# Reordering the output-integer stage of a quantized gated feed-forward: VectorE's products and maxima in runs, six GpSimd products from two pairs of buffers

**Profile.** How to read it: one execution, slowest core, us unless ns; L and a number is a source line. 1 busy time by engine, 2 the same in 40 slices (tenths; PEclk the granted TensorE clock), 3 DMA queues, 4 the chain that set the end, 5 groups by cost and what they waited for, 6 DMA issues and landing times. The chain is left out here.

```text
span 718.1 us, 14825 instructions
## 1 busy us (share of the span) xinstructions
PE 606.7 (84%) x5185; PEld 465.2 (65%) x5185; DVE 588.3 (82%) x968; ACT 443.7 (62%) x652; POOL 161.7 (23%) x221
## 2 busy tenths in 40 slices
PE   3589999999999999999998876999998700069997
PEld 1466888988888888888887652445443300027997
DVE  6517889999999999999999975886699996996442
ACT  1425576566765666666766445445799948948771
POOL 4311232223321333113321000000133223850000
PEclk9869999999999999999999857999999955579999
DMA  6431344324442244422444102000244054501442
GB/s 194 137 52 23 31 68 68 46 38 51 66 66 39 30 64 66 66 31 37 68 60 60 60 15 89 0 1 1 92 189 174 22 216 137 180 0 39 139 143 87
DMA packets 39718, 52.83 MB, mean 74 GB/s; under 512 B 6492, under 2 KB 32284, under 8 KB 39676
## 3 DMA queue, kind: packets, MB, share of 16 engines
q1 hardware_dynamic: 38524, 51.49, 32.1%
q10 hardware_dynamic: 1152, 0.79, 0.4%
HBM read 22.74 MB, written 16.81 MB: 55 GB/s over the span
## 5 line engine op out<-in xcount | busy, mean ns | idle before, releaser
L904 ACT ACTIVATE pt<-sbr 126x504 f32<-126x504 f32 x192 | 111.8, 617 | 35.9 <-PE ps L710 20.9
L828 DVE TENSOR_REDUCE mx<-ps 126x2 f32<-126x504 f32 (+1 forms) x192 | 121.2, 672 | 14.3 <-PE ps L673 14.2
L816 DVE TENSOR_TENSOR sbr<-ps,biasT 126x504 f32<-126x504 f32 x192 | 119.6, 672 | 13.6 <-PE ps L691 13.4
L670 PE MATMUL ps<-biasN,antib 126*126 126x504 bf16 x192 | 74.6, 388 | 4.1 <-DMA k_st<-kl 4.1
L673 PE MATMUL ps<-k_st,q_st 65*126 65x252 f16 (+1 forms) x512 | 74.2, 247 | 0.0
L673 PEld LDWEIGHTS ps<-k_st,q_st 65*126 65x126 f16 x512 | 60.0, 138 | 17.7 <-issue 2.9
L1180 PE MATMUL ps<-x2t,wgT 128*128 128x504 f16 x288 | 64.8, 385 | 4.0 <-DVE x2t L1334 3.3
L1180 PE MATMUL ps<-x2t,wuT 128*128 128x504 f16 x288 | 63.0, 376 | 5.1 <-ACT raws L1556 5.1
L978 POOL TENSOR_TENSOR ve<-mv,epsc 126x2 f32<-126x2 f32 x32 | 6.2, 195 | 266.7 <-DVE mv L849 266.7
L691 PE MATMUL ps<-q_st,k_st 66*126 66x252 f16 (+1 forms) x512 | 64.8, 249 | 1.5 <-DVE sbr L816 1.1
L1509 PE MATMUL ps<-wdT,raws 128*126 128x256 f16 x480 | 63.1, 273 | 0.0
(11 more groups left out here) (202 smaller groups left out, 1430.1 us busy)
## 6 DMA issues: line engine op xcount, KB each, us to landing
up_raw<-raws SPq DMA_DIRECT2D x11, 756.0 KB, 3.2
x2t<-up_raw SPq DMA_DIRECT2D x6, 756.0 KB, 6.5
q_st<-qh SPq DMA_DIRECT2D x32, 128.0 KB, 3.8
k_st<-kh SPq DMA_DIRECT2D x32, 128.0 KB, 5.1
res<-hall SPq DMA_DIRECT2D x16, 252.0 KB
x2t<-res SPq DMA_DIRECT2D x16, 252.0 KB
out<-x2t SPq DMA_DIRECT2D x16, 252.0 KB
raws<-up_raw SPq DMA_DIRECT2D x5, 756.0 KB, 4.3
```

Source lines behind the costliest of these rows:

```text
L670: nc.tensor.matmul(dst, antib[0:TT], biasN[0:TT, heads[0]:heads[-1] + 1, N - w:N], start=True, stop=True)
L816: nc.vector.tensor_tensor(sbr[0:TT, n % 4].rearrange("p (h w) -> p h w", w=w), ps[0:TT, score_bank[name, n], 0:2 * N].rearrange("p (h w) - ...
L828: nc.vector.tensor_reduce(mx[0:TT, half, first:first + 2 * len(heads) - 1:2], ps[0:TT, score_bank[name, n], 0:2 * N].rearrange("p (h w) -> ...
L904: nc.scalar.activation(pt[0:TT, n // 3 % 2, n % 3], sbr[0:TT, n % 4], ACT.Exp).then_inc(S["exp_r"], 1)
```

**Timings so far.**

- time, median of 3 runs: 719.53 us (717.79 to 719.71)
- the profiled execution's own time: 719.92 us
- its span in the profile: 718.1 us
- VectorE busy in the span: 588.3 us (82%)
- ScalarE busy: 443.7 us (62%)
- GpSimd busy: 161.7 us (23%)
- TensorE matmul busy: 606.7 us (84%)
- `inv_p` known, by the timeline: 597.15 us
- last maximum of the stage ended: 647.74 us

**Computes.**

```python
def act_qdq(x):
    qmax = 2.0 ** (ACT_BITS - 1) - 1.0
    scale = jnp.maximum(jnp.max(jnp.abs(x)) / qmax, 1e-12)
    return jnp.clip(jnp.round(x / scale), -qmax - 1.0, qmax) * scale

def fixed_qdq_u16(x):
    scale = 1.0 / 65536.0
    return jnp.clip(jnp.round(x / scale), 0.0, 65535.0) * scale

x = act_qdq(x)
up = act_qdq(x @ lpbq_dequant(w_up).T)
gate = act_qdq(x @ lpbq_dequant(w_gate).T)
sig = fixed_qdq_u16(jax.nn.sigmoid(gate))
gate = act_qdq(gate * sig)
o = act_qdq(gate * up)
return o @ lpbq_dequant(w_down).T
```

**Change tried.**

- The tiles whose product GpSimd makes are now 2, 5, 7, 10, 12 and 15 (before: 1, 4, 7, 10, 13), and the tiles whose up integers it makes are 3, 5, 10 and 15 (before: 2, 5, 8, 11, 14).
- GpSimd's int32 tiles alternate between two pairs of buffers, the old one and `sq[0]`, `sq[1]`, which the stage before has finished with.
- Up integers 0, 1 and 2 on ScalarE, and 3 and 5 on GpSimd, can be made before `inv_p` is known.
- VectorE makes the gate's integers of tile 0 (a new instruction right behind `inv_p`), so ScalarE makes 15 instead of 16.
- VectorE's products and maxima stand in runs: two or three products, then two to five maxima, those of GpSimd's products late in a run.

```diff
         wide2 = wuT[:].rearrange("p a k n -> p (a k n)").bitcast(I32)[:, 0:UW]
-        O_POOL, UQ_POOL = list(range(1, TL - 1, 3)), list(range(2, TL, 3))
+        wides = [(wide, wide2), (sq[0][:], sq[1][:])]
+        O_POOL, UQ_POOL, G2_DVE = [2, 5, 7, 10, 12, 15], [3, 5, 10, 15], [0]
+        POOL_ORDER = [("uq", 3), ("uq", 5), ("o", 2), ("o", 5), ("o", 7), ("uq", 10), ("o", 10), ("o", 12), ("uq", 15),
+                      ("o", 15)]
+        ACT_FIRST = [("uq", 0), ("uq", 1), ("uq", 2)]
+        ACT_REST = [("g2", 1), ("g2", 2), ("g2", 3), ("uq", 4), ("g2", 4), ("uq", 6), ("g2", 6), ("g2", 5), ("uq", 7),
+                    ("g2", 7), ("uq", 8), ("g2", 8), ("uq", 9), ("g2", 9), ("uq", 11), ("g2", 11), ("g2", 10),
+                    ("uq", 12), ("g2", 12), ("uq", 13), ("g2", 13), ("uq", 14), ("g2", 14), ("g2", 15)]
+        O_ORDER = [("o", 0), ("o", 1), ("max", 0), ("max", 1), ("o", 3), ("o", 4), ("o", 6), ("max", 3), ("max", 4),
+                   ("max", 2), ("max", 6), ("max", 5), ("o", 8), ("o", 9), ("o", 11), ("max", 8), ("max", 9),
+                   ("max", 7), ("max", 11), ("max", 10), ("o", 13), ("o", 14), ("max", 13), ("max", 12), ("max", 14),
+                   ("max", 15)]
...
+        def g2_done(eng, n):
+            if n in G2_DVE:
+                wait(eng, "dint_r", 1)
+            else:
+                wait(eng, "g2_r", [m for what, m in ACT_REST if what == "g2"].index(n) + 1)
...
+        def turn_of(n):
+
+            return O_POOL.index(n) if n in O_POOL else n - sum(i < n for i in O_POOL)
+
         def uq_slot(n):
-            return wide if n in O_POOL else gq[(n + 1) % 3][:]
+            return wides[turn_of(n) % 2][0] if n in O_POOL else gq[(turn_of(n) + 1) % 3][:]
 
         def g2_slot(n):
-            return wide2 if n in O_POOL else g2[n % 3]
+            return wides[turn_of(n) % 2][1] if n in O_POOL else g2[turn_of(n) % 3]
+
+        def slot_free(eng, n):
+
+            i = turn_of(n)
+            if n in O_POOL:
+                wait(eng, "po_r", i - 1)
+            else:
+                wait(eng, "o_r", i - 2)
 
         def uq_free(eng, n):
 
-            if n in O_POOL:
-                i = O_POOL.index(n)
-                o_done(eng, O_POOL[i - 1] if i else -1)
-            elif n < 3:
-                wait(eng, "p_r", TL - 2 + n)
-            else:
-                o_done(eng, n - 3)
+            if n not in O_POOL and turn_of(n) < 3:
+                wait(eng, "p_r", TL - 2 + turn_of(n))
+            elif n in O_POOL and turn_of(n) == 1:
+                wait(eng, "p_r", TL - 1)
+            slot_free(eng, n)
...
                 step_of(dve, "pap", col["least_p"], "step_p", "inv_p")
+                nc.vector.tensor_scalar(g2_slot(0), gat[:, TURN[0]], col["inv_p"], None, ALU.mult
+                                        ).then_inc(S["dint_r"], 1)
                 times(dve, "size_u", "step_u", col["unit_u"])
...
-                for n in range(TL):
-                    if n not in O_POOL:
+                for what, n in O_ORDER:
+                    if what == "o":
                         uq_done(dve, n)
-                        wait(dve, "g2_r", n + 1)
+                        g2_done(dve, n)
                         nc.vector.tensor_tensor(gat[:, TURN[n]], g2_slot(n), uq_slot(n), ALU.mult
                                                 ).then_inc(S["o_r"], 1)
-                    if n >= 1 and n - 1 not in O_POOL:
-                        largest_o(n - 1)
-                    if n >= 2 and n - 2 in O_POOL:
-                        largest_o(n - 2)
-                largest_o(TL - 1)
+                    else:
+                        largest_o(n)
...
+                def gate_integers(n):
+                    slot_free(act, n)
                     nc.scalar.activation(g2_slot(n), gat[:, TURN[n]], ACT.Copy, scale=col["inv_p"]
                                          ).then_inc(S["g2_r"], 1)
+
+                wait(act, "sc_r", scalars_at["inv_u"])
+                for what, n in ACT_FIRST:
+                    up_integers(n)
+                wait(act, "sc_r", scalars_at["inv_p"])
+                for what, n in ACT_REST:
+                    if what == "uq":
+                        up_integers(n)
+                    else:
+                        gate_integers(n)
...
                 wait(pool, "sc_r", scalars_at["inv_u"])
-                for n in range(TL):
-                    if n in UQ_POOL:
+                for what, n in POOL_ORDER:
+                    if what == "uq":
                         raw_there(pool, n)
                         uq_free(pool, n)
                         nc.gpsimd.tensor_scalar(uq_slot(n), raw_of(n), col["inv_u"], 0.0, ALU.mult, ALU.add
                                                 ).then_inc(S["puq_r"], 1)
-                    if n in O_POOL:
+                    else:
                         uq_done(pool, n)
-                        wait(pool, "g2_r", n + 1)
+                        g2_done(pool, n)
                         nc.gpsimd.tensor_tensor(o_of(n), g2_slot(n), uq_slot(n), ALU.mult).then_inc(S["po_r"], 1)
```

More of the change, by code:

```diff
@@ L105, in audio_tower @@
             wo_ps h2_r spilled bns2_r mv2_r ve2_r rstd2_r nb2_r nm2_r nm_r xn2_r x2T_ps x2_r ax_r
-            po_r puq_r doq_r doh_r xi_r xqh_r xq_r ag_r ared par sc_r ap_r ao_r oq_r oh_r ol_r
+            po_r puq_r dint_r doh_r xi_r xqh_r xq_r ag_r ared par sc_r ap_r ao_r oq_r oh_r ol_r
             g_ps g_r u_ps raw_r au_r gq_r sig_r sq_r p_r g2_r uq_r o_r""".split()
@@ L1441, in low @@
                             nc.vector.tensor_scalar(part(oq[0], m, e), o_part(c, m, e), col["inv_o"], None, ALU.mult
-                                                    ).then_inc(S["doq_r"], 1)
-                            wait(dve, "doq_r", k + 1)
+                                                    ).then_inc(S["dint_r"], 1)
+                            wait(dve, "dint_r", len(G2_DVE) + k + 1)
                             nc.vector.tensor_copy(part(oh[0], m, e), part(oq[0], m, e)).then_inc(S["doh_r"], 1)
@@ L1587, in up_integers @@
                                          ).then_inc(S["uq_r"], 1)
-                wait(act, "sc_r", scalars_at["inv_u"])
-                up_integers(0)
-                wait(act, "sc_r", scalars_at["inv_p"])
-                for n in range(TL):
-                    if n > 0 and n not in UQ_POOL:
-                        up_integers(n)
-                    if n in O_POOL:
-                        uq_free(act, n)
-                    else:
-                        o_done(act, n - 3)
+                def gate_integers(n):
+                    slot_free(act, n)
                     nc.scalar.activation(g2_slot(n), gat[:, TURN[n]], ACT.Copy, scale=col["inv_p"]
                                          ).then_inc(S["g2_r"], 1)
+                wait(act, "sc_r", scalars_at["inv_u"])
[7 more added lines that the diff above has]
+                        gate_integers(n)
                 wait(act, "sc_r", scalars_at["inv_o"])
```

**Outcome.** Slower: a run takes 0.86% more time than it did.

| | before | after |
|---|---|---|
| time, median | 719.62 us (717.42 to 722.25, 8 runs) | 724.54 us (723.21 to 728.56, 8 runs) |
| ratio to before | | 1.0086, 95% interval 1.0061 to 1.0112 |
| the profiled execution's own time | 719.92 us | 725.03 us |
| its span | 718.1 us | 723.2 us |
| start to `inv_p` known | 597.15 us | 594.37 us |

A forecast was written before the change was run, and what follows sets the result against it. VectorE was taken to bound the time from inv_p to its last reduction. Removing 1.6 and 4.4 us gave about 6.0 us, less 0.4 us kept back: 713.6 us predicted, range 711.9 to 716.6.

The forecast's parts named there:

- That GpSimd's products stand still under VectorE's products, run freely under its maxima, and so fit: Stage after inv_p: six GpSimd products and two late integer tiles, about 23 us, lie under some 26 us of maxima.
- The strongest objection: GpSimd's two-input work under way when VectorE's product runs begin holds both, or stretches to 4.95 us; time stays 719.5 us.
- The removed work: After inv_p, VectorE has 26 passes instead of 27, 1.6 us less; its 4.4 us wait for GpSimd goes too.
- The added work: VectorE makes integer tile 0 itself, about 0.98 us; its first product starts near 598.9 us, as before.
- The sum: About 6.0 us less on the path that sets the end, with 0.4 us kept back for mistimed hand-overs.
- The part behind the stage: The matrix products behind the stage only start earlier, their warm-up closer to them than before; no size given.

**Why the prediction was wrong.**

**Main cause.** A VectorE product whose two inputs both lie in SBUF and a GpSimd instruction that reads SBUF did not run together in this kernel; whichever was issued second stood still until the first was done (with one exception, a GpSimd scaling, told below), and the profile books that time as busy. The changed order let ScalarE hand GpSimd its tiles while VectorE was inside a run of products. Five of VectorE's ten products were held, four of them for 3.2 us and one for 1.25 us, 14.0 us in all. Ten products took 30.7 us. When six GpSimd products were replaced by plain writes at the same places, the same ten took 16.8 us. When four waits held GpSimd's products back until VectorE's run was over, they took 17.4 us, the stage fell from 58.6 to 45.2 us, and the kernel from 724.54 to 713.33 us.

The Trainium skill, page "SBUF — State Buffer", section "Who interferes with whom", says that a VectorE instruction "with two SBUF inputs contends with a GpSimd instruction that reads SBUF", and not with one that only writes it, and that issue order decides who blocks. The traces agree: 4.91 us for a product issued behind a GpSimd product, 4.87 us for a GpSimd product issued behind one of VectorE's, and 1.73 us for a product with a GpSimd write beside it. They agree on the issue order but for one case: a GpSimd scaling issued at 628.77 us waited also for a product of VectorE that was issued at 630.30.

**That GpSimd's products stand still under VectorE's products, run freely under its maxima, and so fit.** Half right, and this is the step that failed: the overlap was priced for GpSimd alone, and what it costs VectorE was put at nothing. The evidence was a GpSimd product of 4.95 us with 1.7 us of VectorE's products over it, against 3.38 us without. In that stage of the kernel before, GpSimd's products were issued behind a VectorE product that was already running, and ended before the next one (621.52 against 623.09 us), so it showed only one of the two orders of issue. The other order was to be seen once in the same trace, in the stage before (VectorE's L1394 has two inputs in SBUF as well):

```profile
522.70 1.45 POOL L1624 TENSOR_SCALAR sq<-sig 128x1512 int32<-128x1512 f32 x1 [2.67 <-ACT sig L1578]
522.89 2.83 DVE L1394 SCALAR_TENSOR_TENSOR gat<-sq,gq 128x1512 f32<-128x1512 int32 x1
...
623.09 3.37 DVE L1425 TENSOR_TENSOR gat<-sig,gq 128x1512 f32<-128x1512 int16 x2
```

VectorE's instruction, issued 0.19 us behind a GpSimd scaling, took 2.83 us where 1.72 or 1.73 us are usual. This order costs the engine that bounds the stage. The conclusion that GpSimd waits for the maxima by itself did not follow: it gets in between two products of a run. After the change one GpSimd product was issued at 607.50 us, 0.15 us before the run's second product at 607.65, and that product then took 4.91 us.

**The strongest objection named the right mechanism and too low a price.** It said that GpSimd's two-input work under way when a run of products begins holds both engines up, that maxima then wait, and that the time stays at 719.5 us. It foresaw meetings at the start of a run; only one of the five held products was the first of its run, the others were the second or third. And no maximum ever waited (VectorE had 0.0 us idle): the loss was in the products. The first meeting can be estimated from the kernel before: ScalarE's tiles took 1.45 us each there, back to back, so the integers of tile 2, its second tile, are ready about 3.0 us behind `inv_p`, while VectorE's first two products run from about 1.7 to 5.0 us behind it. GpSimd issued a product about 0.15 us after ScalarE had finished its input, or right behind its own last instruction. In the changed kernel three of its six products were issued inside a run of VectorE's products and a fourth 0.07 us ahead of one.

**The removed work, right.** One product of 1.64 us less for VectorE, and the wait of 4.4 us for GpSimd's integer tile gone: VectorE's idle time ahead of products is 0.0 us after the change.

**The added work, right.** VectorE's scaling of tile 0 was estimated at 0.98 us and took 1.01 us. The first product started 1.88 us behind `inv_p` (594.37 to 596.25), and 1.69 us before the change (597.15 to 598.84); the two were forecast to be the same.

**The sum.** Less 6.0 us was forecast for a stage without meetings. With the four waits added the stage is 5.4 us shorter than before (50.62 to 45.24 us), and with the reads gone altogether 6.0 us (44.60 us). The terms of the sum were sound; 14.0 us of holding were missing from it, and 8.0 us more is what is left. A small slip stands beside it: 6.0 us less 0.4 us kept back gives 713.9 us from 719.5, not the 713.6 us that were forecast.

**The part behind the stage, right.** The warm-up products came at other moments, but from the reduction over the maxima to the end the traces of the kernel before, the changed kernel and its three variants all show 70.2 to 70.3 us.

**What to carry to other kernels.**

When work moves from VectorE to GpSimd, list for each GpSimd instruction that reads SBUF which VectorE instruction can be in flight at the moment of issue. Beside a maximum with one input it costs nothing; beside a product with two SBUF inputs the later of the two stood still here for the rest of the other, in all cases but one. If VectorE is the bottleneck, a semaphore that holds GpSimd back until VectorE's run of products is over can make the kernel faster although it only adds waiting: here four such waits took 13.3 us off the stage. And a long mean of an elementwise instruction with no idle time before it can be a wait in disguise: look at the single instructions, and at whether an instruction of the other engine ends just one usual length (here 1.6 us) before the long one ends.

**What the runs showed of the hardware.**

- A GpSimd instruction can slip into a run of VectorE's products issued back to back. It need not wait for the end of the run, though once it waited for two products: a scaling issued at 628.77 us took 4.57 us instead of 1.53, and lengthened only the third product of the run, from 1.72 to 2.97 us. Why it let two products pass stays open.
- GpSimd's product of 128x1512 int32 took 3.39 to 3.41 us under maxima, and the maxima kept their mean of 1.71 us beside it; a write of the same tile took 1.36 us.
- What a GpSimd scaling costs VectorE when it is first: 1.25 us for that third product, and 1.1 us for VectorE's instruction at 522.89 us, issued 0.19 us behind a scaling of 1.45 us. With the four waits added, a scaling that was in its last 0.3 us when a run of three products began made the run 0.18 us longer (5.19 against 5.01 us).
- One input from SBUF was not enough to hold VectorE. Earlier in the kernel before, VectorE adds a table in SBUF to scores in PSUM (the separate memory for matrix results) while GpSimd multiplies two tiles in SBUF; three such sums back to back took 1.86 us, and over the whole kernel all 192 took between 664 and 683 ns, beside GpSimd or not. GpSimd's product beside them took 1.28 us, and 1.26 us with VectorE idle.

```profile
44.13 1.26 POOL L992 TENSOR_TENSOR h<-h,bc 126x512 f32<-126x512 f32 x1 [12.30 <-ACT h L927]
...
121.49 1.28 POOL L992 TENSOR_TENSOR h<-h,bc 126x512 f32<-126x512 f32 x1 [0.54 <-ACT h L927]
121.51 1.86 DVE L816 TENSOR_TENSOR sbr<-ps,biasT 126x504 f32<-126x504 f32 x3 [0.74 <-PE ps L691]
```
